# Selection matrices built with the lists, norm groups of four pairs, x scaled on ScalarE, and offsets read one search later in a sparse graph layer

### Which function is being tuned?

```python
def reference(x, adj, weightr, weightd, bias):    # x (4096, 256), adj (4096, 4096) of 0 and 1, some 2 ones per row
    A = adj + eye(4096)
    deg = A.sum(axis=1)
    dinv = where(deg > 0, rsqrt(deg), 0)
    A = A * dinv[:, None] * dinv[None, :]
    h = concatenate([x[:2048] @ weightr, x[2048:] @ weightd])
    out = leaky_relu(A @ h + bias, 0.01)
    return layernorm(x + out)                     # over the 256 columns, eps 1e-5
```

### What was edited?

Five things change. VectorE builds the 56 early selection matrices right after the lists of their batch, and the 40 of the end in two runs (28 before the last lists, 12 after) into the two `raw` buffers whose tiles are done; no matrix waits for a slot any more, and none is built between endings. The groups of pairs that share one root and one shift are four pairs (0 to 3, 4 to 7), then 14 and 15, then 8 to 11, then 12 and 13 singly; before they were two pairs each, the last two single. ScalarE scales x in place by the root of the degree, nine pairs during the load, six after it and the last within the end's loop, so that VectorE's ending adds a pair in one operation. ScalarE instead of VectorE makes the last four diagonal matrices. Offsets, steps and lists are read by VectorE one search later in the load; TensorE's small matmul of the check moves behind four stages of the end.

```diff
-S_RING = 20
 DIAGS = 12
 Y_BUFS = 8
 AFTER = 3
 Z_PAIRS = 8
 U_AHEAD = 2
-S_AHEAD = 12
-FULL_AT = 16
+X_EARLY = 9
+END_GROUPS = ((0, 1, 2, 3), (4, 5, 6, 7), (14, 15), (8, 9, 10, 11), (12,), (13,))
...
+    LAST_ROWS = range(TILES - BATCH, TILES)
+    end_stages = [N_EARLY + n for n, R in enumerate(ENDS) if R not in LAST_ROWS]
+    last_stages = [N_EARLY + n for n, R in enumerate(ENDS) if R in LAST_ROWS]
+    built = sorted((R, s) for R, segs in stage_segs[:N_EARLY] for s in segs)
+    S_EARLY = len(built)
+    built += [(stage_segs[k][0], s) for k in [*end_stages, *last_stages] for s in stage_segs[k][1]]
...
+    def spread_of(n):
+
+        if n < S_EARLY:
+            return spread[:, n, :]
+        b, first = ((TILES - 3) % RAW, n - S_EARLY) if n - S_EARLY < TILES else ((TILES - 2) % RAW, n - S_EARLY - TILES)
+        return raw[:, b, first * P:(first + 1) * P]
...
+            def scale_x(m):
+                act.wait_ge(root_ok, m + 1)
+                for t in (2 * m, 2 * m + 1):
+                    nc.scalar.activation(x_all[:, t, :], x_all[:, t, :], ACT.Copy,
+                                         scale=root[:, t:t + 1]).then_inc(xs_ok, 1)
...
+                if t % 2 == 0 and 0 <= t // 2 - 3 < X_EARLY:
+                    scale_x(t // 2 - 3)
...
+            for m in range(X_EARLY, PAIRS - 1):
+                scale_x(m)
...
+                if k == 1:
+                    for n in firsts[EARLY_DIAGS:]:
+                        if stage_segs[n][0] in LAST_ROWS:
+                            make_diag(n)
+                    scale_x(PAIRS - 1)
...
-            def build(k):
+            def build(R):
                 nonlocal n_built
-                R, segs = stage_segs[k]
                 dve.wait_ge(lane_ok, R // BATCH + 1)
-                for s in segs:
-                    if n_built >= S_RING:
-                        dve.wait_ge(y_ps, stage_of[built[n_built - S_RING]] + 1)
-                    nc.vector.tensor_scalar(spread[:, n_built % S_RING, :], lanes32[:, :],
-                                            lane_row[:, R * NS + s:R * NS + s + 1], None,
+                while n_built < len(built) and built[n_built][0] == R:
+                    cell = R * NS + built[n_built][1]
+                    nc.vector.tensor_scalar(spread_of(n_built), lanes32[:, :], lane_row[:, cell:cell + 1], None,
                                             ALU.is_equal).then_inc(spread_ok, 1)
                     n_built += 1
...
-                    if t % BATCH == 0 and 0 <= j < BATCHES and s == 0:
+                    if t % BATCH == 0 and 0 <= j < BATCHES and s == 1:
                         starts_of(j)
                         reach_of(j)
-                    if t % BATCH == 0 and 0 <= j < BATCHES and s == 1:
+                    if t % BATCH == 0 and 0 <= j < BATCHES and s == 2:
                         steps_of(j)
-                    if t % BATCH == 1 and 0 <= j < BATCHES and s == 1:
+                    if t % BATCH == 1 and 0 <= j < BATCHES and s == 2:
                         lanes_of(j)
-                for _ in visits_of(t - 1):
-                    build(stage)
-                    stage += 1
+                if 1 <= t % BATCH <= 2 and j >= 0:
+                    for R in range(j * BATCH + 2 * (t % BATCH) - 2, j * BATCH + 2 * (t % BATCH)):
+                        if n_built < S_EARLY:
+                            build(R)
...
+            for k in end_stages:
+                build(stage_segs[k][0])
             lanes_of(BATCHES - 1)
...
-            for k in range(S_AHEAD):
-                build(N_EARLY + k)
-            dve.wait_ge(root_ok, PAIRS)
-            for g in range(BATCHES):
-                dve.wait_ge(x_ld[g], 16)
-            for k in firsts[EARLY_DIAGS:]:
-                n, R = first_no[k], stage_segs[k][0]
-                dve.wait_ge(y_ps, firsts[n - DIAGS] + 1)
-                nc.vector.tensor_scalar(diag[:, n % DIAGS, :], ident[:, :], root[:, R:R + 1], None,
-                                        ALU.mult).then_inc(end_diag, 1)
+            for k in last_stages:
+                build(stage_segs[k][0])
 
             def ending(k):
                 zk = z_pair(k)
                 dve.wait_ge(u_ok, k + 1)
                 then(nc.vector.scalar_tensor_tensor(zk, zk, SLOPE, zk, ALU.mult, ALU.max))
-                for v in range(2):
-                    R = ENDS[2 * k + v]
-                    i = nc.vector.scalar_tensor_tensor(z_pair(k, v, 1), x_all[:, R, :], root[:, R:R + 1],
-                                                       z_pair(k, v, 1), ALU.mult, ALU.add)
-                then(i)
+                R = ENDS[2 * k]
+                dve.wait_ge(xs_ok, R + 2)
+                then(nc.vector.tensor_tensor(zk, x_all[:, R:R + 2, :].rearrange("p t n -> p (t n)"), zk, ALU.add))
```

More of the change, by code:

```diff
@@ L59, in make_plan @@
     rest = [R for R in range(TILES) if R not in full]
-    ends = rest[:FULL_AT] + full + rest[FULL_AT:]
+    ends = [2 * m + v for ms in END_GROUPS for m in ms for v in range(2)]
     lasts = {R: (*todo[R // 2 * 2], NS - 1) for R in ends}
@@ L93, in sparse_path @@
     place = {g: n for n, g in enumerate(ringed)}
-    built = [(R, s) for R, segs in stage_segs for s in segs]
+    LAST_ROWS = range(TILES - BATCH, TILES)
[4 more added lines that the diff above has]
+    built += [(stage_segs[k][0], s) for k in [*end_stages, *last_stages] for s in stage_segs[k][1]]
     built_at = {g: n for n, g in enumerate(built)}
@@ L108, in sparse_path @@
     ring = sb("ring", [P, RING, C])
-    spread = sb("spread", [P, S_RING, P])
+    spread = sb("spread", [P, S_EARLY, P])
     junk = sb("junk", [P, ROW], bf16)
@@ L160, in sparse_path @@
     sum_ok, find_ok = sem("sum_ok"), sem("find_ok")
-    parts_ok, two_ok, end_diag = sem("parts_ok"), sem("two_ok"), sem("end_diag")
+    parts_ok, two_ok = sem("parts_ok"), sem("two_ok")
     deg_ok, pow_ok = sem("deg_ok"), sem("pow_ok")
-    xT_ps, xT_ok, h_ps, g_ok = sem("xT_ps"), sem("xT_ok"), sem("h_ps"), sem("g_ok")
+    xT_ps, xT_ok, h_ps, g_ok, xs_ok = sem("xT_ps"), sem("xT_ok"), sem("h_ps"), sem("g_ok"), sem("xs_ok")
     count_ok, start_ps, pay_ok, steps_ps = sem("count_ok"), sem("start_ps"), sem("pay_ok"), sem("steps_ps")
@@ L174, in sparse_path @@
     PAIRS = TILES // 2
-    GROUPS_END = [(2 * q, 2 * q + 1) for q in range(TILES // 4 - 1)] + [(TILES // 2 - 2,), (TILES // 2 - 1,)]
+    GROUPS_END = []
+    for ms in END_GROUPS:
+        GROUPS_END.append(tuple(range(sum(map(len, GROUPS_END)), sum(map(len, GROUPS_END)) + len(ms))))
     group_of = {k: q for q, ks in enumerate(GROUPS_END) for k in ks}
+    def spread_of(n):
[3 more added lines that the diff above has]
+        return raw[:, b, first * P:(first + 1) * P]
     def y_pair(k):
@@ L418, in add_rows @@
                 if k in first_no:
[L419 to L422, removed]
+                    pe.wait_ge(diag_ok, first_no[k] + 1)
                     nc.tensor.matmul(y_ps_of(k), diag[:, first_no[k] % DIAGS, :], bias_rows[:, :],
@@ L428, in add_rows @@
                     pe.wait_ge(landed, value)
-                    i = nc.tensor.matmul(y_ps_of(k), spread[:, built_at[R, s] % S_RING, :], rows,
+                    i = nc.tensor.matmul(y_ps_of(k), spread_of(built_at[R, s]), rows,
                                          start=False, stop=s == segs[-1], skip_group_check=True)
@@ L450, in _ @@
                     stage += 1
-            pe.wait_ge(bad_ok, 1)
-            nc.tensor.matmul(list_bank[:, 0:1], ones[:, :], marks[:, 2:3], start=True, stop=True).then_inc(bad_ps, 1)
             while stage < len(stage_segs):
@@ L455, in _ @@
                 stage += 1
+                if stage == N_EARLY + 4:
+                    pe.wait_ge(bad_ok, 1)
+                    nc.tensor.matmul(list_bank[:, 0:1], ones[:, :], marks[:, 2:3], start=True, stop=True).then_inc(bad_ps, 1)
         @block.gpsimd
@@ L605, in _ @@
             n_built = 0
-            def build(k):
+            def build(R):
                 nonlocal n_built
-                R, segs = stage_segs[k]
                 dve.wait_ge(lane_ok, R // BATCH + 1)
-                for s in segs:
-                    if n_built >= S_RING:
-                        dve.wait_ge(y_ps, stage_of[built[n_built - S_RING]] + 1)
-                    nc.vector.tensor_scalar(spread[:, n_built % S_RING, :], lanes32[:, :],
-                                            lane_row[:, R * NS + s:R * NS + s + 1], None,
+                while n_built < len(built) and built[n_built][0] == R:
+                    cell = R * NS + built[n_built][1]
+                    nc.vector.tensor_scalar(spread_of(n_built), lanes32[:, :], lane_row[:, cell:cell + 1], None,
                                             ALU.is_equal).then_inc(spread_ok, 1)
                     n_built += 1
-            stage = 0
             for t in range(TILES + 1):
@@ L639, in _ @@
                     count_batch(t // BATCH)
+            dve.wait_ge(sum_ok, TILES - 1)
```

(18 more changed lines are left out.)

### What does the profiler show before the change?

The page is one execution under the profiler, slowest core; times in us unless marked ns, Lnnn a source line. Parts: engine busy times, 40 slices in busy tenths (PEclk is TensorE's granted clock), DMA queues, the critical chain, the costliest instruction groups (busy, mean ns, idle before and its releaser), DMA issues.

```text
span 292.2 us, 3101 instructions
## 1 busy us (share of the span) xinstructions
PE 172.5 (59%) x722; PEld 133.1 (46%) x722; DVE 246.3 (84%) x571; ACT 190.2 (65%) x251; POOL 120.9 (41%) x166
## 2 busy tenths in 40 slices
PE   1415426246063998609607995969697867677400
PEld 0314314234053887408505874858475544456300
DVE  0798499979979989996997999799966999997970
ACT  2556877768677878976986568789842444345450
POOL 6001101101153730610424785757878777776000
PEclk9987575675575899557966997979999999997955
DMA  6999999999999999999999999998533365656231
GB/s 227 399 420 419 412 417 420 408 421 418 399 424 409 405 404 415 415 391 425 419 365 411 408 404 401 410 397 341 153 90 107 94 174 167 179 172 176 88 108 41
DMA packets 32331, 93.18 MB, mean 319 GB/s; under 512 B 4019, under 2 KB 16950, under 8 KB 32310
## 3 DMA queue, kind: packets, MB, share of 16 engines
q1 hardware_dynamic: 23094, 76.16, 65.2%
q0 software_dynamic: 4608, 12.59, 14.1%
q10 hardware_dynamic: 4608, 4.20, 4.2%
HBM read 84.54 MB, written 8.39 MB: 318 GB/s over the span
## 4 chain that ended last, share of the span: by engine, by line
DMA 46%; issue 14%; DVE 13%; ACT 8%; POOL 7%; PE 6%; SPq 2%; ACTq 1%; POOLq 0%
DMA s_raw<-in_adj_dram 35%; DMA s_ring<-rows,s_lane_idx 11%; DVE s_found L565 7%; ACT s_junk L305 6%; POOL s_ring L504 6%; PE s_bank L429 3%; PE s_bank L381 3%; SPq L238 2%; DVE s_raw L674 1%; DVE s_raw L671 1%; ACTq L278 1%; ACT s_acc L272 1%; PE s_bank L417 1%; DVE s_stats L678 1%; ACT s_raw L335 1%
## 5 line engine op out<-in xcount | busy, mean ns | idle before, releaser
L565 DVE FIND_INDEX8 s_found<-s_ones,s_raw 128x8 uint32<-128x1416 f32 (+1 forms) x96 | 150.7, 1582 | 0.0
L305 ACT ACTIVATE s_junk<-s_raw 128x4120 bf16<-128x4120 f32 x31 | 112.8, 3638 | 39.9 <-DMA s_raw<-in_adj_dram 39.8
L504 POOL DMA_INDIRECT s_ring<-rows,s_lane_idx x96 | 95.1, 990 | 31.0 <-issue 22.2
L381 PE MATMUL s_bank<-s_weights,s_x_cols 128*128 128x256 f32 x128 | 50.5, 563 | 65.9 <-ACT s_x_cols L265 44.4
L381 PEld LDWEIGHTS s_bank<-s_weights,s_x_cols 128*128 128x128 f32 x128 | 35.1, 286 | 75.7 <-issue 63.9
L429 PE MATMUL s_bank<-s_ring,s_spread 128*128 128x256 f32 x192 | 61.4, 408 | 13.8 <-DMA s_ring<-rows,s_lane_idx 13.4
L417 PE MATMUL s_bank<-s_acc,s_ident 128*128 128x256 f32 x160 | 51.6, 406 | 6.0 <-ACT s_acc L321 6.0
L512 POOL TENSOR_SCALAR s_deg<-s_sums 128x2 f32<-128x2 f32 x15 | 4.3, 290 | 114.0 <-ACT s_junk L305 114.0
L429 PEld LDWEIGHTS s_bank<-s_ring,s_spread 128*128 128x128 f32 x192 | 35.3, 198 | 30.1 <-issue 14.6
L417 PEld LDWEIGHTS s_bank<-s_acc,s_ident 128*128 128x128 f32 x160 | 31.4, 203 | 10.6 <-ACT s_acc L321 6.5
L335 ACT ACTIVATE s_raw<-s_raw,s_stats 128x256 f32<-128x256 f32 x32 | 16.7, 589 | 13.4 <-DVE s_stats L697 13.4
(11 more groups left out here) (73 smaller groups left out, 137.6 us busy)
## 6 DMA issues: line engine op xcount, KB each, us to landing
s_raw<-in_adj_dram SPq DMA_DIRECT2D x64, 704.0 KB, 11.8
s_raw<-in_adj_dram SPq DMA_DIRECT2D x32, 640.0 KB, 9.6
s_x_all<-in_x_dram SPq DMA_DIRECT2D x8, 512.0 KB, 11.1
rows<-s_acc ACTq DMA_DIRECT2D x32, 128.0 KB, 7.1
out_dram<-s_raw SPq DMA_DIRECT2D x16, 256.0 KB, 2.3
s_ring<-rows,s_lane_idx POOLq DMA_INDIRECT x96, 4.7
s_weights<-in_L_gnn_weightr_dram SPq DMA_DIRECT2D x1, 256.0 KB, 8.4
s_weights<-in_L_gnn_weightd_dram SPq DMA_DIRECT2D x1, 256.0 KB, 14.3
```

The source lines that it names most:

```text
L305: nc.scalar.activation(junk[:, :], raw[:, t % RAW, :], ACT.Abs, accum_out=sums[:, t:t + 1]).then_inc(sum_ok, 1)
L381: i = nc.tensor.matmul(h_banks[m % 2][:, v * C:(v + 1) * C], x_cols[:, m % 2, v * KC + k, :], weights[:, side, k, :], start=(k == 0), stop ...
L504: nc.gpsimd.indirect_dma_start(rows, None, tables[s], bass.IndirectOffsetOnAxis(ap=lane_idx[:, R * NS + s:R * NS + s + 1], axis=0)).then_i ...
L565: return nc.vector.max_index(found[:, t // BATCH % 2, t % BATCH, s, :], ones[:, 0:K], seg_cols(t, s, K))
```

### What were the times without the change?

| | |
|---|---|
| Median of 3 runs | 293.67 us (292.31 to 294.46) |
| Profiled execution, its time | 293.74 us |
| Its span | 292.2 us |
| VectorE (DVE) busy | 246.3 us, 84% |
| ScalarE (ACT) busy | 190.2 us, 65% |
| TensorE (PE) busy | 172.5 us, 59% |
| GpSimd (POOL) busy | 120.9 us, 41% |
| DMA share, 40 to 195 us | 1.02 to 1.03 of 16 engines, 404 to 413 GB/s |
| DMA share, 205 to 275 us | 0.35 to 0.65 |
| VectorE busy in 225 to 265 us | 37.5 of 40 us |
| ScalarE idle before its sums, waiting for adj | 39.8 us |

### Did it help?

Faster: a run takes 0.91% less time than it did.

Over 20 runs of each, the kernel before took 293.83 us and the changed one 290.35 us. The ratio is 0.9909 with a 95% interval of 0.9885 to 0.9933: the change makes the kernel faster by 0.9%, some 2.7 us. Two slow executions are left out of the ratios: one of the kernel before at 298.31 us, and one of the changed kernel with its old groups at 324.69 us, whose granted clock was 0.58 where the others had 0.80 to 0.84.

The account below looks back on a forecast made before the run. It took the DMA engines to bound the load, then gathers and a lagging VectorE side by side. With 1 to 2 us won in the load and nothing, within 0.5 us, in the tail, it forecast 292.3 us, range 288.5 to 295.5.

Parts of the forecast that it names:

- The load gives at most 1 to 2 us: Adjacency load: reading offsets one search later removes most of VectorE's 14.8 us stall, but full transfers limit the gain to 1 to 2 us.
- Nine scalings of x fit into ScalarE's waits: During the load: the nine early pairs of x, 18 operations of about 0.4 us, fit into ScalarE's waits for data.
- VectorE's loop would need about 2.8 us per pair and keep up: End's loop: VectorE needs some 2.8 us per pair instead of 3.5; the last pair's variance comes near 278 instead of 282.
- The groups of four give that gain back on ScalarE: Tail: pair 14's root (about 277.5) precedes pairs 10 to 13, which run to about 282; last pair from about 284.5.
- Nothing, within 0.5 us, is left of the end: Tail after the load: VectorE's gain and the held-back normalizations leave no gain, within 0.5 us.
- The last gather and the last matmuls stay: After the load: gathers keep their order, about one every 1.25 us, the last beginning at 268.48; matmuls end near 273.4.
- The way to 297 us: Strongest opposite case: ScalarE's twelve late scalings (5 us) and bunched stores delay banks and gathers, adding 4 us; slower by over 1%: 0.17.

### Why was the prediction right, and where it was not?

**The main cause: VectorE's stall for the offsets held back the next loads of the adjacency.** Reading offsets, steps and lists one search later, alone, in the kernel before, gave a ratio of 0.9934 (0.9908 to 0.9961), 1.9 us of the change's 2.7. Leaving reads early and only issuing the offsets' matmul ahead of the eight matmuls that make the rows gave the same, 0.9937 (0.9911 to 0.9963); VectorE's waits for the offsets fell from 14.8 to 1.7 us there, while 8.3 us of waits for steps and lists came up. With the whole change but early reads, the kernel took 1.0034 times the time of before. A load into one of the three buffers can only be issued when VectorE has searched and ScalarE has summed the tile in it. At the stall near 132 us the tile's last search began at 137.80 us before and the load behind it was issued at 139.50 us; with late reads alone these were 136.08 and 137.78 us, and with the offsets' matmul first the load was issued at 137.28 us. From 145 to 150 us 390 GB/s moved before and 415 with late reads.

The forecast was 292.3 us, with 1 to 2 us from the load and nothing, within 0.5 us, from the end; measured were 290.35 us, within the range. The gain was about twice the forecast one: 2.7 us by the ratio, 3.5 us by the medians, against 1.4 us. Point by point:

- *The load gives at most 1 to 2 us.* The size held: 1.9 us. The reason given for the bound failed. It said that transfers stayed full through the stalls, going by a DMA share of nine tenths or more. In the kernel before the share stood at 1.01 from 150 to 155 us while only 358 GB/s moved, and at 1.03 with 390 GB/s there with late reads. The bytes showed the hole, the share didn't. The Trainium skill (Perfetto Trace Analysis, Identifying the Most-Contended Engine) says to judge DMA by its HBM utilization, as 16 engines make occupancy misleading; this trace agrees, by the 358 GB/s at a share of 1.01.
- *Nine scalings of x fit into ScalarE's waits.* This step failed for a kernel with early reads. With the scalings the last degrees came at 215.85 us, with x scaled on VectorE at 212.86 us, and the ratios are 1.0034 and 0.9959. ScalarE did have 39.8 us of waiting, but its next operations release TensorE, and TensorE's offsets release VectorE: near 55 us a scaling put off the copy of x's columns from 55.92 to 56.58 us and the offsets' matmul from 60.13 to 60.78 us, and waits for the offsets went from 11.7 to 14.8 us. With late reads no such loss is seen: the last degrees come at 210.90 us with the scalings, and at 211.19 us with late reads alone.
- *VectorE's loop would need about 2.8 us per pair and keep up; the last variance near 278, 4 us sooner.* The pace held: pairs follow at 2.52 us without a shift and 3.45 us with one, which makes 2.9 us with six shifts in sixteen pairs (an estimate), and VectorE idled 10.7 us between pairs. That the last variance began at 277.70 us is luck. The forecast left the last matmuls at 272.8 us and so put the variance some 5 us behind them; measured are matmuls at 270.56 us and 7.14 us behind them, against 9.35 us before and 8.62 us with late reads alone. Of the 4 us that VectorE was to gain, 1.5 to 2.2 us came.
- *The groups of four give that gain back on ScalarE: the root of the first single pair at 277.5 us, ten normalizations held until 283, the last one at 284.5.* The order held, the size failed. The root did stand ahead of ten normalizations in one stretch of 5.01 us, but it began at 274.45 us and the last normalization at 280.68 us, 2.98 us behind the last variance where 6.5 us were forecast and 2.04 us measured before. The sum had put this root half a microsecond ahead of the last variance (278), though a whole pair of 2.8 us by its own pace lies between them; 3.25 us were measured. So the ten in one stretch gave back 0.9 us and not 4. With the old groups in the changed kernel the last normalization came 9.35 us behind the last matmuls instead of 10.12, at the same ratio of 0.9906.
- *Nothing, within 0.5 us, is left of the end.* This came out near the truth because the two sizes above were both too large and of opposite sign. From the last matmuls to the last normalization it took 11.39 us before, 10.66 with late reads alone and 10.12 in the changed kernel: the remade end shows 0.5 us, in one execution each. The ratios say no more: 0.9934 and 0.9909 have overlapping intervals.
- *The last gather and the last matmuls stay.* This failed, and it is the other term that was mis-sized. The last gather began 1.0 us earlier and the last matmuls 2.2 us earlier than before. Of the 2.2 us, 1.9 are there with late reads alone (272.78 against 270.93), where the end's code is as before. The last degrees are 1.2 us earlier in that kernel, and the gathers behind them pass that on nearly whole (56.1 us from the last degrees to the last gather before, 56.6 after). The rest arises between the last gather and its matmuls, 4.3 us before and 3.2 with late reads; one execution each doesn't show why.
- *The way to 297 us: late scalings and bunched stores delay banks and gathers.* It didn't happen: the last gather began at 267.51 us instead of 268.48.

What stays open is whether building the end's matrices ahead and moving x to ScalarE win anything in the changed kernel: with both put back the ratio was 0.9950 (0.9922 to 0.9978), 0.4% more than the changed kernel with overlapping intervals, and the one traced execution, the fastest of twelve, ended no later. That some of the rest counts is shown with early reads and x on VectorE, 0.9959 (0.9935 to 0.9984) from matrices built ahead, groups and diagonals together; which of them does it isn't shown. The four diagonals and the moved matmul of the check weren't tried alone.

### What carries over to other kernels?

Judge a transfer-bound stretch by the bytes moved in it, not by the busy share of its DMA engines: here a stretch that moved a tenth less than its neighbours stood some 10 us behind a late issue. Compare two executions over equal times, since slices with the same number cover different times, and the one in which the load ends looks like a hole. When an engine that frees load buffers waits for a tiny result of another engine, look at what stands ahead of that result in the other's program order; issuing it earlier, or reading it one piece of work later, each won 0.6 to 0.7% here for a few moved lines. And before filling an engine's idle time, follow what its next operation releases, since idle time of an engine in such a chain is not free room. When a sum puts two dependent events at nearly the same time, check it against the pace that the same sum assumes.

### What did the runs show of the hardware?

TensorE served these matmuls in the order written: one of 0.22 us waited from 130.6 us, when its input was counted, until 134.49 us behind eight of together 3.75 us that it had no data in common with; issued ahead of them, it ran at 129.19 us. The Trainium skill (TensorE: Matmul & The Clock Gate, Step-by-step: what each phase is for) says that only weight loads are pulled ahead and that matmuls keep program order; the trace agrees, by these rows.

The granted clock in 130 to 135 us was 0.50, that is 1.2 GHz, after 7.5 us in which TensorE had waited, so the eight matmuls in front of the offsets ran at the lower level just where VectorE waited for what stood behind them.

In the end's loop one add of 512 columns took 692 ns on VectorE and a scaled add of 256 columns 484 ns. Two of these overlap at their edges, so by busy time the merging saved less than the means say: 11.1 us for 16 merged adds against 14.1 us for 32 scaled ones, 0.19 us per pair. The scalings that this moved to ScalarE kept it busy for 5.8 us in 14 of them, 0.41 us per tile.
